# Experts: six buffers instead of four, rows and first weights of a tile reloaded once the inner layer has read them, second weights later

### What is the reference?

```python
h1 = jax.nn.gelu(jnp.einsum('ecd,edh->ech', h, w1) + b1[:, None, :], approximate=False)
h2 = jnp.einsum('ech,ehd->ecd', h1, w2) + b2[:, None, :]
```

### Which lines change?

The number of buffers B goes from 4 to 6 for rows, both weights and bias parts. One semaphore per buffer for the weights becomes two, so that the inner layer waits for the first weights alone and the output layer for the second weights and bias. A new semaphore, signalled by TensorE when it comes to the output layer of tile t and the inner layer of tile t is done, lets SyncE reload the rows and the first weights; the reload of the second weights and the bias still waits for the output layer. The loops are unrolled by six, with five tiles after them.

```diff
@@ -1844,7 +1844,7 @@
         ps = lambda n, s, d: ctx.enter_context(nc.psum_tensor(n, s, d))
         sem = k.sem
         HK = HID // P
-        B = 4
+        B = 6
         tab = sb("etab", [1, 4 * P], I32)
         b1r = sb("b1r", [EXPERTS, HID], F32)
         b1T = sb("b1T", [P, HK, EXPERTS], F32)
@@ -1867,11 +1867,13 @@
         s_b2s = sem("b2_parts_stored")
         s_bt = sem("b1_transposed")
         s_b = sem("b1T_ready")
-        s_ld = [sem("expert_loaded%d" % b) for b in range(B)]
+        s_l1 = [sem("first_weights_loaded%d" % b) for b in range(B)]
+        s_l2 = [sem("second_weights_loaded%d" % b) for b in range(B)]
         s_lx = [sem("expert_rows_loaded%d" % b) for b in range(B)]
         s_tr = sem("xt_transposed")
         s_xT = sem("xTe_ready")
         s_h = sem("hidden_summed")
+        s_hd = sem("first_weights_used")
         s_g = sem("gelu_ready")
         s_y = sem("outputs_summed")
         s_yc = sem("outputs_copied")
@@ -1884,7 +1886,8 @@
             with eng.Fori(0, MT // B) as i:
                 for u in range(B):
                     body(i * B + u, u, i)
-            body(MT - 1, 0, MT // B)
+            for t in range(MT // B * B, MT):
+                body(t, t % B, MT // B)
 
         @block.sync
         def _(sp):
@@ -1900,12 +1903,15 @@
                 e = sp.value_load(tab[0:1, bass.ds(t, 1)], min_val=0, max_val=EXPERTS - 1)
                 at = sp.value_load(tab[0:1, bass.ds(t + 2 * P, 1)], min_val=0, max_val=SLOTS // P)
 
+                sp.wait_ge(s_hd, t + 1)
+                sp.sem_inc(idle["sp"], 1)
+                sp.dma_start(xt[:, u, :], k.xbuf[bass.ds(at * P, P), :]).then_inc(s_lx[u], 16)
+                sp.dma_start(w1[:, u, :, :], k.w1[bass.ds(e, 1), :, :].rearrange("a (c p) n -> p (a c) n", p=P)).then_inc(s_l1[u], 16)
+
                 sp.wait_ge(s_y, t + 1)
                 sp.sem_inc(idle["sp"], 1)
-                sp.dma_start(xt[:, u, :], k.xbuf[bass.ds(at * P, P), :]).then_inc(s_lx[u], 16)
-                sp.dma_start(w1[:, u, :, :], k.w1[bass.ds(e, 1), :, :].rearrange("a (c p) n -> p (a c) n", p=P)).then_inc(s_ld[u], 16)
-                sp.dma_start(w2[:, u, :, :], k.w2[bass.ds(e, 1), :, :].rearrange("a (c p) n -> p (a c) n", p=P)).then_inc(s_ld[u], 16)
-                sp.dma_start(b2[:, u, :], k.b2parts[bass.ds(e, 1), :, :].rearrange("a j n -> (a j) n")).then_inc(s_ld[u], 16)
+                sp.dma_start(w2[:, u, :, :], k.w2[bass.ds(e, 1), :, :].rearrange("a (c p) n -> p (a c) n", p=P)).then_inc(s_l2[u], 16)
+                sp.dma_start(b2[:, u, :], k.b2parts[bass.ds(e, 1), :, :].rearrange("a j n -> (a j) n")).then_inc(s_l2[u], 16)
             tiles(sp, load)
 
         @block.tensor
@@ -1917,6 +1923,7 @@
             last.then_inc(s_bt, 1)
             pe.sem_inc(s_y, B)
             pe.sem_inc(s_h, 2)
+            pe.sem_inc(s_hd, B)
             pe.wait_ge(s_b, 1)
 
             def turn(t, w, loaded):
@@ -1933,7 +1940,7 @@
             def hidden(t, w, loaded):
 
                 u = w % 2
-                pe.wait_ge(s_ld[w], loaded)
+                pe.wait_ge(s_l1[w], loaded)
                 pe.wait_ge(s_xT, t + 3)
                 pe.wait_ge(s_g, t + 1)
                 pe.sem_inc(idle["pe"], 1)
@@ -1943,8 +1950,12 @@
                                          start=(d == 0), stop=(d == 1))
                 last.then_inc(s_h, 1)
 
-            def outputs(t, w):
+            def outputs(t, w, loaded):
                 u = w % 2
+                pe.wait_ge(s_l2[w], loaded)
+
+                pe.wait_ge(s_h, t + 3)
+                pe.sem_inc(s_hd, 1)
 
                 pe.wait_ge(s_yc, t + 1)
                 pe.wait_ge(s_g, t + 3)
@@ -1958,13 +1969,13 @@
                 if turning:
                     turn(t + 2, (u + 2) % B, i * 16 + (32 if u + 2 >= B else 16))
                 if hiding:
-                    hidden(t + 1, (u + 1) % B, i * 48 + (96 if u + 1 >= B else 48))
-                outputs(t, u)
+                    hidden(t + 1, (u + 1) % B, i * 16 + (32 if u + 1 >= B else 16))
+                outputs(t, u, i * 32 + 32)
 
             pe.wait_ge(s_o3, 1)
             turn(0, 0, 16)
             turn(1, 1, 16)
-            hidden(0, 0, 48)
+            hidden(0, 0, 16)
             with pe.Fori(0, MT // B - 1) as i:
                 for u in range(B):
                     step(i * B + u, u, i, True, True)
```

### Where does the old version spend its time?

One profiled execution on the slowest core, in us unless ns is written; L12 is line 12 of the kernel. 1 busy time (PEld: TensorE's weight loads), 2 busy tenths in 40 slices (PEclk: granted clock), 3 DMA queues, 4 the chain that ended last, 5 costly groups with the idle time before them and its releaser, 6 DMA issues. The chain is left out here.

```text
span 6853.5 us, 105197 instructions
## 1 busy us (share of the span) xinstructions
PE 4416.8 (64%) x22463; PEld 2760.6 (40%) x22464; DVE 4328.0 (63%) x8841; ACT 2065.4 (30%) x3823; POOL 3476.4 (51%) x3174
## 2 busy tenths in 40 slices
PE   6999977777333333366666665566666553889973
PEld 3455533333100000044444444444444432778851
DVE  8999988888899999956666665322222227111126
ACT  0000013333899999722212221200000000223322
POOL 1000037776455555477777775377777756011135
PEclk9999999999666666578888887778877766999985
DMA  0000013333100001045666666344544662889952
GB/s 5 17 9 10 9 38 84 83 85 91 60 27 29 28 27 30 19 96 98 98 96 97 97 97 90 122 153 152 157 152 155 228 98 91 266 253 290 286 174 81
DMA packets 363232, 699.34 MB, mean 102 GB/s; under 512 B 77224, under 2 KB 222126, under 8 KB 354960
## 3 DMA queue, kind: packets, MB, share of 16 engines
q0 software_dynamic: 139872, 326.25, 23.8%
q1 hardware_dynamic: 216080, 340.22, 15.1%
q10 hardware_dynamic: 7200, 32.03, 1.2%
HBM read 511.16 MB, written 187.14 MB: 102 GB/s over the span
## 5 line engine op out<-in xcount | busy, mean ns | idle before, releaser
L109 POOL DMA_INDIRECT slots_by_target<-pay,target_slot x831 | 965.2, 1162 | 662.0 <-PE OE L940 428.1
L1017 POOL DMA_INDIRECT rowsS<-hyperedge_rows,idxS x928 | 1007.8, 1086 | 339.4 <-issue 281.3
L1474 POOL DMA_INDIRECT rows<-h_table,idxT x928 | 959.4, 1034 | 387.8 <-issue 270.4
L1496 PE MATMUL pm<-rows,ohT 128*128 128x257 f32 x1856 | 659.1, 519 | 507.0 <-issue 311.5
L940 PE MATMUL OE<-Pb,xs 128*32 128x512 f32 (+1 forms) x2352 | 411.2, 864 | 738.4 <-DVE xs L804 738.4
L1496 PEld LDWEIGHTS pm<-rows,ohT 128*128 128x128 f32 x1856 | 465.4, 262 | 685.4 <-issue 597.2
L1549 DVE TENSOR_TENSOR ohT<-iota,edgesT 128x512 f32<-128x512 f32 x232 | 160.6, 693 | 873.4 <-PE pm L1496 844.7
L643 PE MATMUL running<-onehot_edge,onehot_node 128*128 128x512 bf16 (+1 forms) x2784 | 572.1, 355 | 209.5 <-DVE onehot_edge L624 87.1
L1070 PE MATMUL pmS<-rowsS,ohS 128*128 128x256 f32 x1856 | 628.5, 498 | 96.5 <-DVE rowsS L1191 85.3
L438 PE MATMUL placed_sums<-onehot_tile,onehot_row 128*128 128x464 f16 x3328 | 670.5, 359 | 0.3 <-DVE onehot_tile L505 0.3
L595 POOL TENSOR_TENSOR log_counts<-snap 128x1251 f32<-128x1251 f32 x49 | 130.0, 2653 | 966.5 <-ACT snap L663 965.7
(11 more groups left out here) (334 smaller groups left out, 7260.0 us busy)
## 6 DMA issues: line engine op xcount, KB each, us to landing
w<-in_L_gnn_w_dram SPq DMA_DIRECT2D x322, 512.0 KB
expert_inputs<-zeroE SPq DMA_DIRECT2D x64, 1024.0 KB
negative_log_counts<-log_counts ACTq DMA_DIRECT2D x49, 625.5 KB, 3.1
negative_log_counts<-no_edge POOLq DMA_DIRECT2D x49, 625.5 KB
log_counts_in<-negative_log_counts SPq DMA_DIRECT2D x49, 625.5 KB, 3.8
xt<-expert_inputs SPq DMA_DIRECT2D x161, 128.0 KB, 2.9
expert_outputs<-ye POOLq DMA_DIRECT2D x161, 128.0 KB
rowsS<-hyperedge_rows,idxS POOLq DMA_INDIRECT x928
```

What stands on the lines that cost most here:

```text
L109: self.pool.indirect_dma_start(self.table[:, :], bass.IndirectOffsetOnAxis(ap=self.slot[:, c:c + 1], axis=0), self.pay[:, c, :], None, bou ...
L1017: pool.indirect_dma_start(rows[:, n % B, q, :], None, k.OEB[:, :], bass.IndirectOffsetOnAxis(ap=idx[:, n * Q + q:n * Q + q + 1], axis=0), ...
L1474: pool.indirect_dma_start(rows[:, n % B, q, 0:FEAT], None, k.H[:, :], bass.IndirectOffsetOnAxis(ap=idx[:, n * Q + q:n * Q + q + 1], axis=0 ...
L1496: last = pe.matmul(pm[:, (u % 2) * (Q // 2) + g, 0:FEAT + 1], oh[:, u, q, :], rows[:, u, q, :], start=(q % 2 == 0), stop=(q % 2 == 1))
```

### What were the times without the change?

| | us |
|---|---|
| time, median of 3 runs | 6876.19 |
| lowest and highest | 6860.58, 6904.64 |
| profiled execution | 6855.11 |
| its span in the trace | 6853.5 |
| expert stage, first to last output copy | 5852.4 to 6612.8 |

### Did it help?

Run time stayed within half a per cent, up by 0.49%.

The change makes the kernel slower: 6914.71 us median of 36 runs (6873.95 to 6930.18) against 6878.41 us (6828.99 to 6917.91) of the kernel before in as many runs, ratio 1.0049 with a 95% interval of 1.0037 to 1.0061. That is 36 us by the medians. The runs of after also lie closer together: their standard deviation, worked out from the times, is 11 us against 20 us.

What follows compares the result with a forecast made beforehand. The prediction took TensorE, DMA engines and the chain of output stores as nearly level in the expert stage; 6876 less 3 (buffers) less 27 (earlier loads) gave about 6846 us, stated as 6848 us, range 6800 to 6905.

Steps and rivals of the forecast that it cites:

- What bounds the stage: Expert stage, 764 us: TensorE, DMA engines and output stores nearly level; TensorE waits 54.9 us for row copies, 3.2 for loads.
- Six buffers by themselves: Expert stage: the two more load buffers alone buy little, perhaps 3 us.
- the overlap of loads and stores: Expert stage: rows and first weights leave about one output layer earlier, shortening about half of 54.9 us of waits: 27 us.
- up to 2.2 us less ahead of a store: 640 KB of rows and first weights leave earlier, only 512 KB go beside the store; sized at 293 GB/s.
- one bad tile: Bad stretch of the expert stage: store issued at 6092.03, 1.15 us after a 1152 KB burst began, delays the next output copy.
- The reserve of the stage: Expert stage: all 161 tiles at 4.26 us take 685 us, so the change can win at most about 79 us.
- The way to the other side: Expert stage: six tiles' loads back up DMA queues, half the tiles take 5.8 us, half 4.26; stage 810, kernel about 6922 us.
- that slow store: Store issued at 6092.03 in the bad stretch; the next output copy goes only at 6097.85, 5.8 us, more than a tile.

### Why was the prediction wrong?

The main cause of the measured loss is the moment at which the second weights are loaded. The kernel keeps one output store outstanding, and the landing of each store lets VectorE copy a later output, then the turned rows that TensorE waits for. After the change the 512 KB of second weights leave at most 1.2 us ahead of 93 of 134 stores; such a store lands in 4.4 us, and with 0.9 us until GpSimd's next issue it takes 5.2 to 5.3 us from store to store. With only the second weights moved behind the next tile's first loads, the changed kernel took 6871.42 us against 6914.09 us of the kernel before beside it, ratio 0.9930 in place of the change's 1.0049. With two stores outstanding and the loads as changed it took 6786.73 us, ratio 0.9807.

The steps of the prediction:

- What bounds the stage was read rightly: TensorE waited for the chain of stores through VectorE's copies (54.9 us), hardly for loads (3.2 us). With the stores taken off the path of the kernel before, it gained 1.55% (ratio 0.9845).
- Six buffers by themselves were put at 3 us. Alone they measured 1.0003 (0.9974 to 1.0032), nothing that can be told from zero, and too little to make the loss of 1.0049 (1.0037 to 1.0061).
- The step that failed is the overlap of loads and stores: that sending rows and first weights one output layer earlier leaves "up to 2.2 us less ahead of a store" and so wins 27 us. It was drawn from one bad tile, in which the store followed the start of the whole 1152 KB burst by 1.15 us. For such tiles it was true: stores within 1.2 us of the last weights landed in 5.4 us before and 4.4 us after. But most stores of the kernel before did not stand there: 85 of 138 were issued 2.4 us or more behind the last weights, just ahead of the next burst, and landed in 3.3 to 3.6 us. The split took that place away from them: after it, 93 of 134 stores stood within 1.2 us of the second weights, and with the split and four buffers 130 of 142. A mixture of tiles of about 4.2 us and 6.4 us, 4.75 us in the mean, became mostly 5.2 to 5.3 us, 5.05 us in the mean. The waits of TensorE for the rows' copy were to fall by 27 us and rose from 54.9 to 109.2 us. The stage of the profiled executions grew by 47 us; the forecast was a fall. How many stores have the good place differs between executions: with six buffers alone and a time as before (ratio 1.0003) it was 56 of 135, in an execution at that kernel's median, while the profile of the kernel before is one 23 us under its median.
- The reserve of the stage was put at 79 us, from a good stretch of 4.26 us a tile. That was short: with two stores outstanding the old release of the loads took 106 us less than the kernel before beside it with four load buffers and 120 us less with six, and the stage took 666.6 and 660.4 us, 94 and 100 us under the profile of before. Even the good stretch was held by stores at times: all 24 idle times of its output copies ended with a landing. In it inner layers follow each other after 4.14 us where no copy held them (6175.35 and 6179.49 us) and after 4.41 us where the rows' copy stood behind an output copy that waited for a store (6183.75 and 6188.16 us).
- The way to the other side was named with nearly the right time, 6922 us against 6914.71, but with the wrong cause. It laid the later landings to six tiles of loads in the queues; the six buffers alone showed no loss, and the split with four buffers showed 1.0038 (1.0019 to 1.0058). Its number was luck: the 5.8 us that it gave to half of the tiles is a landing without the 0.9 us behind it (from that slow store to the next were 6.58 us, 6092.03 to 6098.61 us), and the tiles came out not half slow and half good but nearly even. The forecast of 6848 us missed by 67 us, and the measured time lies 10 us above the range.

The scatter between runs fits the same account, though no run was made on it. Kernels in which the place of the store among the loads can drift have a standard deviation of 20 to 28 us (the kernel before, and six buffers alone); with the split it is 8 to 11 us, with the second weights moved 7 us, and with two stores outstanding 2 to 4 us (the last two of four runs a kernel).

What remains open is why some stretches of the kernel before hold the good place and others the bad one. A good spell in the profile of before lasts up to about 35 tiles, a bad one about a dozen; nothing was run on what makes it change over.

### What carries over to other kernels?

When every store is waited for before the next is issued, its landing time can become part of the loop, and a large load issued just ahead of it, as the 512 KB here, is paid for in that landing. Look first at who ends the idle time of the copy that fills the stored buffer; if it is the storing queue, try a second store outstanding before anything is done to the loads. And before moving a burst, read a good tile as well as a bad one: the tiles that had no wait have the most to lose.

### What did the runs show of the hardware?

- The landing of a 128 KB store grew from 3.3 us to 5.4 us with its place behind the loads of another queue (3.0 us or more behind the last of them, and under 0.7 us), at a mean DMA share of only 0.86. The Trainium skill, in "DMA: Bandwidth & Descriptors", section "Queues, rings and completion order", says that each DMA engine takes turns, packet by packet, between the queues that have work for it. The trace agrees so far as that a store behind a fresh burst of 1152 KB landed 2.1 us later, and not later by the whole burst (an estimate: 4.0 us at the good stretch's 293 GB/s). The same page, section "Anatomy of one DMA — SWDGE (gpsimd) path", gives about 2.0 us plus the bytes at 436 GB/s; as an estimate that is 2.3 us for this store. The trace of the kernel before agrees where no load is near: seven stores of its stage that went over 6 us behind the last weights landed in 2.1 to 2.8 us. It shows 3.3 us at the best usual place, and the other traces show 4.2 us in the median after the change and 5.1 us with the DMA engines 0.98 busy, so beside other traffic the measured landing is the one to plan with.
- With two stores outstanding the stage moved 321 GB/s at a DMA share of 0.98 while TensorE was busy for all of 550 us; a good stretch of the kernel before had 293 GB/s at 0.92. TensorE and the DMA engines are both nearly full there, at 4.13 us a tile; which of them sets that pace no run here separates.
